# A four-layer recurrent kernel on one core: input products of four steps at once, carried to the gate bank through a ring of rows

## The chip, the cores and the metric

The kernel runs on one NeuronCore of a Trainium2 chip. The engines are named as in the profile: PE is TensorE (matmuls; PEld its weight loads), DVE is VectorE, ACT is ScalarE, POOL is GpSimd, and SP issues the DMAs. The metric is the device time of one execution in microseconds; lower is better.

## The reference

The input x has 16 sequences (B) of 512 steps (T) and 512 features (D). Four layers are added to it in turn. Cut to what matters:

```
x = x + L0(x, h0=cond)            # LSTM: a = x_t@Wx + b + h@Wh; c = sig(f)*c + sig(i)*tanh(g); h = sig(o)*tanh(c)
x = x + L1(x, cond)               # convolution of 16 taps over time, projections, a diagonal linear scan, projection Wo
x = x + L2(x, cond)               # per sequence a matrix base + A B^T of rank 8; L2 returns its x + out
x = x + L3(h0=cond, z=x)          # gate = sig(h@Wh.T + z_t@Wz.T + b); h = tanh(h*(1-alpha) + gate*z_t)
```

L0 and L3 are sequential: step t needs the h of step t-1. L1 and L2 work on 16 steps at a time.

## The kernel before

The 512 steps are cut into 32 chunks of S = 16 steps. All is unrolled in Python: `body(c, p)` of each engine runs over chunks c and steps s, n = 16c + s. The four layers are pipelined: while L0 does step n, L1 works on the chunk before, L2 on the ones before that, and L3 does step n - 48 - LAG, with LAG = 9. So 512 + 48 + 9 = 569 steps are run. In most of them L0 and L3 both take one step (a full step); the first 57 have L0 alone, the last 57 L3 alone.

Each float32 matrix is split into two bf16 parts, hi and lo. A step's products are of 16 batch rows, so the state or the input is the stationary operand (128x32: 16 columns hi, 16 columns lo) and the weights stream past it, 384 or 128 columns at a time. Four such matmuls, j = 0 to 3, write four strips of 32 partitions. Two PSUM banks take the sums: `p_fig` (384 columns, gates f, i, g of L0) and `p_og` (256 columns, gate o of L0 and the gate of L3).

The order of PE in one step, with the lines of the profile:

- `state_products`: wait for the hi part of the new h; L730 (16 matmuls of 384 columns, Wh lo); wait for its lo part; L735 (16, Wh hi). Now `p_fig` is complete and the step is turned over to DVE. Then L741 (32 matmuls of 128 columns: h into gate o) and L750 (32 of 128: h into L3's gate).
- `side_products`: a share of the products of L1 and L2, matmuls on the whole array with 256 columns (L641, L764), 108 in a chunk; none in steps 6 and 7, six to ten in the others.
- `input_products` of the next step: wait for ACT's preset of `p_fig`; L699 (32 matmuls of 384, x into f, i, g). Wait for the preset of `p_og`; L707 (32 of 128, x into o) and L716 (32 of 128, z into the gate).

A preset is ACT's copy of the bias into the bank, by which the next sums start (L512).

The order of DVE in a step is: its side work at the place START; `recurrences`: turn of `p_fig` (L1058), sum of its parts (L1061), turn of `p_og` (L1064), its sum (L1067), the products and the sum for c (L1071, L1076, L1081); side work at the place MID, while ACT forms tanh; then h in hi form (L1087), in full (L1090), in lo form (L1093), and a copy of it for L1 (L1098). Side work is taps of the convolution (L948; `TAPS_AT` says how many at which step and place), the scan of L1 in nine parts (`scan_step`; y in hi and lo form are L979 and L981), x2 and x3 tiles, and `v_step` (three parts, L995, L998, L1001, all at START of step 14).

ACT does in a step: preset of `p_fig` (after the turn), sigmoids, tanh (L545, L546, L552), preset of `p_og`, tanh of the new c (L560); then its side work: products of the convolution (`PRODS_AT`), splits into hi parts. POOL adds those products and forms lo parts.

SP loads x twice a chunk and stores the output, each wait in the order of its queue. In the first 26 steps the weights of L1 to L3 come in 20 loads of 1 MB through two buffers: SP issues load h (L344) when POOL is done with load h - 2, ACT splits it at step h + 2 (`background`, L576), POOL at step h + 3.

## Time and profile before

| | us |
|---|---|
| median of 3 runs | 3210.14 (3207.56 to 3212.03) |
| the profiled execution | 3196.66 |
| its span, first to last instruction | 3194.9 |

| engine | busy us | share of the span | instructions |
|---|---|---|---|
| PE | 2886.4 | 90% | 102314 |
| DVE | 2549.7 | 80% | 7696 |
| ACT | 1720.8 | 54% | 4801 |
| POOL | 1326.6 | 42% | 1578 |

The profiled execution is 13.5 us faster than the median of the timed runs; 1.8 us lie outside its span. Busy time of PE is modelled, since matmuls are pipelined: the distance from one start to the next tells more than the duration.

### The profile page before, as it was taken

The numbers are of one execution on the slowest core, as the hardware profiler recorded it, in microseconds if no ns is written. First come the engines' busy times: TensorE is split into PE (matmuls) and PEld (weight loads), VectorE is DVE, ScalarE is ACT, GpSimd is POOL, SyncE is SP. The second block draws the span as 40 slices with busy tenths as digits, with TensorE's granted clock in tenths as the row PEclk, the third lists the DMA queues.
The fourth block names the chain that finished last, engine by engine and source line by source line (L and its number), as shares of the span: only waits on it lengthen the run. The fifth ranks groups of instructions, "written<-read, shape, count | busy, mean of one in ns | idle before, by whom it ended". The sixth has DMA issues, their size and how long they took to land.

```text
span 3194.9 us, 222490 instructions
## 1 busy us (share of the span) xinstructions
PE 2886.4 (90%) x102314; PEld 2181.3 (68%) x102314; DVE 2549.7 (80%) x7696; ACT 1720.8 (54%) x4801; POOL 1326.6 (42%) x1578
## 2 busy tenths in 40 slices
PE   4778999999999999999999999999999999999765
PEld 3556677777777777777777777777777777777543
DVE  5768888878888888888888888888888788888854
ACT  4556655555555555555555555555555555555532
POOL 1654444444444343444334344444444444444520
PEclk9989999999999999999999999999999999999875
DMA  5420000000000000000000000000000000000000
GB/s 189 159 82 24 17 11 24 25 24 25 19 24 12 24 25 24 25 24 18 24 12 25 24 25 24 25 18 20 16 25 24 24 24 18 25 11 25 16 16 15
DMA packets 18970, 96.70 MB, mean 30 GB/s; under 512 B 2016, under 2 KB 2016, under 8 KB 14960
## 3 DMA queue, kind: packets, MB, share of 16 engines
q1 hardware_dynamic: 18032, 82.46, 7.2%
q8 instruction: 800, 13.11, 1.7%
q14 instruction: 138, 1.13, 0.1%
HBM read 65.68 MB, written 16.78 MB: 26 GB/s over the span
## 4 chain that ended last, share of the span: by engine, by line
PE 68%; DVE 19%; ACT 4%; issue 4%; DMA 2%; POOL 2%; DVEq 0%; SPq 0%; POOLq 0%; ACTq 0%
PE p_fig L699 18%; PE p_fig L730 9%; PE p_fig L735 8%; PE p_og L750 7%; PE p_og L707 6%; PE p_m L764 6%; PE p_og L716 5%; PE p_og L741 5%; PE p_proj L641 4%; DVE gates_turned L1058 2%; DMA stage<-pieces_dram 2%; DVE o_gate_turned L1064 1%; DVE p_conv L948 1%; DVE p_c_pre_g L1081 1%; ACT p_fig L512 1%
## 5 line engine op out<-in xcount | busy, mean ns | idle before, releaser
L387 POOL TENSOR_TENSOR conv<-conv,conv_products 128x256 f32<-128x256 f32 x960 | 678.3, 732 | 1409.1 <-DVE p_c_pre_g L1081 1409.1
L512 ACT ACTIVATE p_fig<-small_params 128x384 f32<-128x384 f32 x512 | 252.8, 494 | 811.7 <-DVE gates_turned L1058 803.9
L1058 DVE STREAM_TRANSPOSE gates_turned<-p_fig 128x384 f32<-128x384 f32 x512 | 297.0, 580 | 280.2 <-PE p_fig L735 274.2
L699 PE MATMUL p_fig<-wx_lo,x_split 128*32 128x384 bf16 x8192 | 432.9, 330 | 91.8 <-ACT p_fig L512 89.2
L730 PE MATMUL p_fig<-wh_lo,states_split 128*32 128x384 bf16 x8192 | 432.1, 327 | 3.3 <-issue 2.2
L735 PE MATMUL p_fig<-wh_hi,states_split 128*32 128x384 bf16 x8192 | 429.5, 326 | 3.5 <-issue 3.5
L699 PE MATMUL p_fig<-wx_hi,x_split 128*32 128x384 bf16 x8192 | 427.4, 328 | 0.7 <-issue 0.7
L530 ACT ACTIVATE conv_products<-stage,small_params 128x256 f32<-128x256 f32 x960 | 427.0, 498 | 1.7
L948 DVE SCALAR_TENSOR_TENSOR p_conv<-stage,small_params,p_conv 128x256 f32<-128x256 f32 x896 | 412.3, 480 | 0.0
L699 PEld LDWEIGHTS p_fig<-wx_lo,x_split 128*32 128x32 bf16 x8192 | 173.2, 96 | 259.1 <-ACT p_fig L512 118.9
L1064 DVE STREAM_TRANSPOSE o_gate_turned<-p_og 128x256 f32<-128x256 f32 (+1 forms) x569 | 239.5, 421 | 92.0 <-PE p_og L750 90.4
L552 ACT ACTIVATE p_o_one_leak_gate<-o_gate_sums 128x128 f32<-128x128 f32 (+1 forms) x569 | 153.6, 270 | 288.0 <-DVE o_gate_sums L1067 285.9
L735 PEld LDWEIGHTS p_fig<-wh_hi,states_split 128*32 128x32 bf16 x8192 | 231.2, 97 | 109.8 <-issue 5.3
L699 PEld LDWEIGHTS p_fig<-wx_hi,x_split 128*32 128x32 bf16 x8192 | 222.4, 98 | 116.0 <-issue 4.3
L560 ACT ACTIVATE stage<-p_c_pre_g 128x128 f32<-128x128 f32 (+1 forms) x569 | 151.6, 266 | 206.1 <-DVE p_c_pre_g L1081 201.7
L750 PE MATMUL p_og<-wg_wp_ws_wo_lo,states_split 128*32 128x128 bf16 x8192 | 225.4, 225 | 39.1 <-DVE states_split L1093 28.2
L750 PE MATMUL p_og<-wg_wp_ws_wo_hi,states_split 128*32 128x128 bf16 x8192 | 231.9, 225 | 30.2 <-issue 29.5
L716 PE MATMUL p_og<-base_wz_lo,z_split 128*32 128x128 bf16 x8192 | 215.9, 225 | 44.1 <-ACT p_og L512 42.8
L730 PEld LDWEIGHTS p_fig<-wh_lo,states_split 128*32 128x32 bf16 x8192 | 198.1, 97 | 65.4 <-issue 7.3
L368 POOL TENSOR_TENSOR z_split<-stage,z_split 128x256 bf16<-128x256 f32 (+1 forms) x144 | 138.5, 964 | 200.7 <-DVE p_c_pre_g L1081 200.7
L741 PE MATMUL p_og<-wh_hi,states_split 128*32 128x128 bf16 x8192 | 213.7, 219 | 6.4 <-issue 6.2
L741 PE MATMUL p_og<-wh_lo,states_split 128*32 128x128 bf16 x8192 | 214.7, 219 | 4.9 <-issue 4.2
(167 smaller groups left out, 6556.2 us busy)
## 6 DMA issues: line engine op xcount, KB each, us to landing
stage<-pieces_dram SPq DMA_DIRECT2D x20, 1024.0 KB, 5.2
x_in<-xT_dram SPq DMA_DIRECT2D x34, 512.0 KB, 4.4
x_res<-xT_dram SPq DMA_DIRECT2D x32, 512.0 KB, 3.5
out_dram<-stage SPq DMA_DIRECT2D x32, 512.0 KB, 3.1
stage<-pieces_dram SPq DMA_DIRECT2D x4, 2048.0 KB, 9.8
stage<-pieces_dram SPq DMA_DIRECT2D x1, 768.0 KB, 15.6
small_params<-small_dram SPq DMA_DIRECT2D x1, 620.0 KB, 3.6
x_res<-pieces_dram SPq DMA_DIRECT2D x1, 256.0 KB, 16.4
```

What stands on the lines that cost most here:

```text
L387: nc.gpsimd.tensor_tensor(t, t, prod[:, (n % RING) * C:(n % RING + 1) * C], ALU.add).then_inc(conv_add, 1)
L512: nc.scalar.activation(bank[:, lo % NA:lo % NA + hi - lo], sp[:, at + lo:at + hi], ACT.Copy).then_inc(done, 1)
L530: ins = nc.scalar.activation(prod[:, (n % RING) * C:(n % RING + 1) * C], src, ACT.Identity, scale=w)
L699: mm(rows(p_a, j, 0, NA), x_stat(pn, k, sn), gates(wx, a, k, j, 0, NA), start=False, stop=False, skip_group_check=True)
L716: mm(rows(p_b, j, P, P), z_stat(q, k, t), wzs(a, k, j), start=False, stop=False, skip_group_check=True)
L730: mm(rows(p_a, j, 0, NA), hs[:, k * HS:k * HS + 2 * B], gates(wh, 1, k, j, 0, NA), start=False, stop=False, skip_group_check=True)
L735: ins = mm(rows(p_a, j, 0, NA), hs[:, k * HS + B:k * HS + 3 * B], gates(wh, 0, k, j, 0, NA), start=False, stop=k == KT - 1, skip_group_che ...
L741: ins = mm(rows(p_b, j, 0, P), hs[:, k * HS + at:k * HS + at + 2 * B], gates(wh, a, k, j, NA, P), start=False, stop=a == 0 and k == KT - 1 ...
L750: ins = mm(rows(p_b, j, P, P), hs[:, (KT + k) * HS + at:(KT + k) * HS + at + 2 * B], wgs(a, k, j), start=False, stop=a == 0 and k == KT - ...
L948: ins = stt(tile(p_c if j < TAPS - 1 else conv, k), src, w, tile(p_c, k), ALU.mult, ALU.add)
L1058: nc.vector.transpose(tza[:, :], p_a[:, 0:NA]).then_inc(a_turn, 1)
L1064: nc.vector.transpose(tzb[:, lo * P:hi * P], p_b[:, lo * P:hi * P]).then_inc(b_turn, 1)
```

## The change

- The x part of gate o and the z part of L3's gate are no longer added step by step into `p_og`. `row_products` forms them for G = 4 steps at once: the stationary operand has 64 columns (16 batch rows of four steps), the weights stream 256 columns at a time, and two halves (h = 0, 1) write partitions 0 to 63 and 64 to 127 of a bank of their own, `p_rows`. Of the four hi and lo products three are left. One group is 48 matmuls, 12 in each step, begun six steps ahead (AHEAD). They stand between `side_products` and `input_products`.
- At n % 4 == 1 ACT copies `p_rows` (128x512) to `rows_out` (`hold_rows`), and SP issues 16 DMAs of 16 rows of 1 KB each to a ring of ENTRIES = 5 slots in SBUF, which hold the bias in their other rows (`move_rows`). ACT's preset of `p_og` now copies the ring's slot of that step (`preset_b`), after its four DMAs. PE waits for this preset only ahead of L741's products.
- x and z are split so that four steps of one batch row stand side by side. The stationary operand of L699 so takes every fourth element.
- LAG is 12, not 9.
- On DVE the copy of h, y hi and v hi go to ACT (`keep_state` at the end of the step, in step 15 at once). v lo is formed at MID of step 14, not at START. The taps, products and L2's products are placed anew, some of POOL's and ACT's work is moved by some steps.
- The 20 loads of the weights are issued by SP in its order of steps: load n - 2 at step n, behind that step's `move_rows`.

```diff
@@ -19,7 +19,10 @@
 N = 64
 TAPS = 16
 R = 8
-LAG = 9
+LAG = 12
+G = 4
+ENTRIES = 5
+AHEAD = 6
 EPS = 1e-5
...
-TAPS_AT = {(0, 1): 1, (1, 0): 2, (1, 1): 1, (2, 0): 1, (2, 1): 1, (3, 0): 2, (3, 1): 1, (4, 0): 2, (5, 0): 2,
-           (6, 0): 1, (7, 0): 1, (8, 0): 1, (8, 1): 1, (9, 1): 1, (10, 1): 1, (11, 0): 2, (11, 1): 1, (12, 0): 2,
-           (12, 1): 1, (13, 0): 2, (13, 1): 1, (14, 0): 1, (14, 1): 1, (15, 0): 2}
-PRODS_AT = {1: 3, 2: 2, 3: 2, 5: 3, 7: 4, 8: 4, 9: 4, 10: 1, 11: 1, 12: 1, 13: 4, 14: 3}
+SCAN_OPS = 8
+V_OPS = 2
+
+TAPS_AT = {(1, 0): 2, (1, 1): 1, (2, 0): 1, (2, 1): 1, (3, 0): 3, (3, 1): 1, (4, 0): 3, (5, 0): 1, (8, 0): 1, (8, 1): 1,
+           (9, 1): 1, (10, 1): 1, (11, 0): 3, (11, 1): 1, (12, 0): 3, (12, 1): 1, (13, 0): 2, (13, 1): 1, (14, 0): 1,
+           (15, 0): 2, (15, 1): 1}
+PRODS_AT = {1: 4, 2: 3, 3: 4, 5: 1, 7: 3, 8: 2, 9: 4, 10: 3, 11: 3, 13: 2, 14: 3}
...
         def x_stat(q, k, t):
-            at = ((q * KT + k) * S + t) * 2 * B
-            return x_s[:, at:at + 2 * B]
-
-        def z_stat(q, k, t):
-            at = ((q * S + t) * KT + k) * 2 * B
-            return z3_s[:, at:at + 2 * B]
+            at = ((q * KT + k) * S // G + t // G) * 2 * G * B + t % G
+            return x_s[:, at:at + 2 * G * B - G + 1:G]
+
+        def steps(t, q, half, k, first):
+            at = ((q * KT + k) * S // G + first // G) * 2 * G * B + half * G * B
+            return t[:, at:at + G * B]
+
+        def entry(n):
+            return ring[:, n % ENTRIES * NB:(n % ENTRIES + 1) * NB]
 
         h_v = hs[:, :].rearrange("p (k q b) -> p k q b", q=3, b=B)
...
+            def move_rows(m):
+
+                sync.wait_ge(rows_held, m // G + 1)
+                for t in range(G):
+                    for j in range(KT):
+                        at = j // 2 * G * B + t
+                        sync.dma_start(entry(m + t)[j * J:j * J + B, :],
+                                       rows_out[at:at + G * B - G + 1:G, j % 2 * NB:(j % 2 + 1) * NB]).then_inc(rows_moved[t], 16)
+
             for n in range(PLACES):
...
-                if has_l0(c) and not (isinstance(c, int) and c == 0):
-                    sync.wait_ge(win_done, KT * c)
-                    sync.dma_start(x_res[:, :], xT[c, :, :]).then_inc(res_loaded, 16)
-                if has_out(c):
-                    sync.wait_ge(out_done, 2 * (c - 3))
-                    sync.dma_start(outT[c - 4, :, :], hist3[:, p * S * W1:(p + 1) * S * W1]).then_inc(out_stored, 16)
-                if has_l0(c):
-                    sync.wait_ge(x_split_lo, 2 * (c + 2))
-                    sync.dma_start(x_in[:, :], xT[c + 2, :, :]).then_inc(x_loaded, 16)
+                for s in range(S):
+                    n = S * c + s
+                    if n % G == 1:
+                        m, (cm, sm) = n + G - 1, divmod(n + G - 1, S)
+                        if has_l0(cm) or has_l3(cm, sm):
+                            move_rows(m)
+                    if 4 <= n < BG_ALL + 2:
+                        background(n - 2)
+                    if s == 2 and c >= 1 and has_l0(c):
...
+            def preset_b(n):
+                act.wait_ge(rows_moved[n % G], 16 * KT * (n // G + 1))
+                nc.scalar.activation(p_b[:, 0:NB], entry(n), ACT.Copy).then_inc(b_bias, 1)
+
+            def hold_rows(m):
+                act.wait_ge(rows_mm, m // G + 1)
+                if m >= G:
+                    for t in range(G):
+                        act.wait_ge(rows_moved[t], 16 * KT * (m // G))
+                nc.scalar.activation(rows_out[:, :], p_rows[:, :], ACT.Copy).then_inc(rows_held, 1)
 
             act.wait_ge(banks_open, 1)
...
+            def keep_state(c, p, s):
+                act.wait_ge(h_split, 2 * (S * c + s) + 4)
+                at = slot_at(HIST0, p, s)
+                nc.scalar.activation(stage[:, at:at + W1], h_new[:, 0:W1], ACT.Copy).then_inc(h_f32, 1)
...
+            def row_products(n):
+
+                m, cm, sm = group_of(n)
+                piece = n + AHEAD - m
+                l0, l3 = has_l0(cm), has_l3(cm, sm)
+                if piece < 2 and not l0 or piece >= 2 and not l3:
+                    return
+                if m >= G and (piece == 0 or piece == 2 and not l0):
+                    pe.wait_ge(rows_held, m // G)
+                if piece < 2 and sm == 0:
+                    pe.wait_ge(x_split_lo, 2 * (cm + 1))
+                q, t = (cm % 2, sm) if piece < 2 else l3_at(cm % 2, sm)
+                if piece >= 2 and t == 0:
+                    pe.wait_ge(z3_lo, KT * (cm - 2) - (0 if piece == 3 else 2))
+                first = 2 * (piece % 2)
+                ins = None
+                for k in range(first, first + 2):
+                    for a, b in ((0, 0), (0, 1), (1, 0)):
+                        for h in range(2):
+                            out = p_rows[h * G * B:(h + 1) * G * B, :].rearrange("p (j x n) -> p j x n", j=2, x=2)
+                            start, stop = k == 0 and (a, b) == (0, 0), k == KT - 1 and a == 1
+                            if piece < 2:
+                                w = wx[a][:, k * KT * D:(k + 1) * KT * D].rearrange("p (j n) -> p j n", j=KT)
+                                ins = mm(out[:, :, 0], steps(x_s, q, b, k, t), w[:, 2 * h:2 * h + 2, NA:], start=start, stop=stop,
+                                         skip_group_check=True)
+                            else:
+                                at = KT * D + (k * KT + 2 * h) * P
+                                w = m1[a][:, at:at + 2 * P].rearrange("p (j n) -> p j n", j=2)
+                                ins = mm(out[:, :, 1], steps(z3_s, q, b, k, t), w, start=start, stop=stop, skip_group_check=True)
+                if piece == 3 or piece == 1 and not l3:
...
                             ins = mm(rows(p_a, j, 0, NA), hs[:, k * HS + B:k * HS + 3 * B], gates(wh, 0, k, j, 0, NA),
                                      start=False, stop=k == KT - 1, skip_group_check=True)
                     ins.then_inc(a_mm, 1)
+                pe.wait_ge(b_bias, n + 1)
+                if l0:
...
-                    ins = nc.vector.tensor_copy(y_s[0][:, :], y[:, :])
                 else:
+                    dve.wait_ge(y_hi, c - 1)
                     ins = tt(y_s[1][:, :], y[:, :], y_s[0][:, :], ALU.subtract)
                 ins.then_inc(scan_op, 1)
...
                        parts_at(0, h3_at, lo, hi).rearrange("p x (k b) -> p x k b", b=B), ALU.mult).then_inc(h_split, 1)
+                    if n > 0:
+                        dve.wait_ge(h_f32, min(n, T))
                     tt(parts_of(h_new, 2)[:, lo:hi], og_v[:, lo:hi], parts_at(0, h3_at, lo, hi), ALU.mult).then_inc(h_made, 1)
                     dve.wait_ge(h_made, n + 1)
                     dve.wait_ge(h_split, 2 * n + 3)
@@ -1094,8 +1207,6 @@
                        parts_of(h_new, 2)[:, lo:hi].rearrange("p x (k b) -> p x k b", b=B),
                        h_v[:, lo * KT:hi * KT, 1, :].rearrange("p (x k) b -> p x k b", k=KT),
                        ALU.subtract).then_inc(h_split, 1)
-                    if l0:
-                        nc.vector.tensor_copy(stage[:, h0_at:h0_at + W1], h_new[:, 0:W1]).then_inc(h_f32, 1)
```

The rest of the diff moves operations from one step to another, as said above, and fits sizes and layouts.

## Rows read from the trace of the kernel before

**Rows 1.** Busy time by engine, windows view, 416 full steps (26 chunks): us, then each engine's busy us.

```profile
498.48:2890.04 2391.56, 2275.89 (x82697) 1732.16 (x82685) 1976.57 (x5929) 1319.28 (x3719) 1008.23 (x1250) 1.00 0.07 22
```

**Rows 2.** Timeline, DVE: a turn of `p_fig` starts each step (start, duration; chunk 30, steps 6 to 10, 13 to 15).

```profile
2834.79 0.58 DVE L1058 STREAM_TRANSPOSE gates_turned<-p_fig 128x384 f32<-128x384 f32 x1 [0.53 <-PE p_fig L735]
...
2840.52 0.57 DVE L1058 STREAM_TRANSPOSE gates_turned<-p_fig 128x384 f32<-128x384 f32 x1
...
2847.01 0.57 DVE L1058 STREAM_TRANSPOSE gates_turned<-p_fig 128x384 f32<-128x384 f32 x1
...
2851.93 0.58 DVE L1058 STREAM_TRANSPOSE gates_turned<-p_fig 128x384 f32<-128x384 f32 x1
...
2857.18 0.58 DVE L1058 STREAM_TRANSPOSE gates_turned<-p_fig 128x384 f32<-128x384 f32 x1 [0.40 <-PE p_fig L735]
...
2873.19 0.58 DVE L1058 STREAM_TRANSPOSE gates_turned<-p_fig 128x384 f32<-128x384 f32 x1 [0.68 <-PE p_fig L735]
...
2879.64 0.57 DVE L1058 STREAM_TRANSPOSE gates_turned<-p_fig 128x384 f32<-128x384 f32 x1
...
2884.56 0.58 DVE L1058 STREAM_TRANSPOSE gates_turned<-p_fig 128x384 f32<-128x384 f32 x1
...
2890.04 0.58 DVE L1058 STREAM_TRANSPOSE gates_turned<-p_fig 128x384 f32<-128x384 f32 x1 [1.14 <-PE p_fig L735]
```

**Rows 3.** Timeline, PE, one full step with six side products (step 9 of chunk 30).

```profile
2852.37 0.40 PE L750 MATMUL p_og<-wg_wp_ws_wo_hi,states_split 128*32 128x128 bf16 x16
...
2852.70 0.28 PE L641 MATMUL p_m<-y_hi,wg_wp_ws_wo_hi 64*128 64x256 bf16 x1
...
2853.26 0.27 PE L641 MATMUL p_m<-y_hi,wg_wp_ws_wo_lo 64*128 64x256 bf16 x1
...
2853.45 0.83 PE L699 MATMUL p_fig<-wx_lo,x_split 128*32 128x384 bf16 x16
...
2854.76 0.40 PE L707 MATMUL p_og<-wx_lo,x_split 128*32 128x128 bf16 x16
...
2855.66 0.82 PE L730 MATMUL p_fig<-wh_lo,states_split 128*32 128x384 bf16 x16
...
2856.96 0.40 PE L741 MATMUL p_og<-wh_lo,states_split 128*32 128x128 bf16 x16
```

**Rows 4.** Timeline, DVE, steps 7 and 8: y in lo form, and h in lo form.

```profile
2845.43 1.27 DVE L981 TENSOR_TENSOR y_lo<-v_bt,y_hi 64x256 bf16<-64x256 f32 x1
...
2850.57 0.29 DVE L1093 TENSOR_TENSOR states_split<-p_o_one_leak_gate,states_split 128x128 bf16<-128x128 f32 x1
```

**Rows 5.** Waits over the 416 full steps: us in total, times, longest.

```profile
PE p_og L750 <- issue: 37.2, 68, 1.2
```

**Rows 6.** Groups of instructions by form: count, busy us, mean ns.

```profile
L948 DVE SCALAR_TENSOR_TENSOR p_conv<-stage,small_params,p_conv 128x256 f32<-128x256 f32 x896 | 412.3, 480 | 0.0
...
L1098 DVE COPY stage<-p_o_one_leak_gate 128x64 f32<-128x64 f32 x512 | 110.0, 215 | 0.0
```

**Rows 7.** Timeline, ACT, steps 5 and 6 of chunk 0: it waits for the weights' loads.

```profile
80.55 0.22 ACT L560 ACTIVATE stage<-p_c_pre_g 128x64 f32<-128x64 f32 x1 [0.24 <-DVE p_c_pre_g L1081]
...
83.00 1.06 ACT L576 ACTIVATE conv_hi<-stage 128x1024 bf16<-128x1024 f32 x1 [2.23 <-DMA stage<-pieces_dram]
...
91.21 2.00 ACT L576 ACTIVATE z_split<-stage 128x1024 bf16<-128x1024 f32 x2 [4.57 <-DMA stage<-pieces_dram]
```

**Rows 8.** Timeline, SP at the start: four issues lie between the starts of these two.

```profile
1.17 0.42 SPq L321 DMA_DIRECT2D conv_products<-cond_dram  x1
...
3.05 0.43 SPq L328 DMA_DIRECT2D stage<-pieces_dram  x1
```

**Rows 9.** DMA issues of the page: count, size, us from issue to landing.

```profile
stage<-pieces_dram SPq DMA_DIRECT2D x20, 1024.0 KB, 5.2
```

**Rows 10.** Timeline, DVE, two of the last steps, in which L3 runs alone.

```profile
3183.13 0.32 DVE L1064 STREAM_TRANSPOSE o_gate_turned<-p_og 128x128 f32<-128x128 f32 x1 [1.24 <-PE p_og L750]
...
3186.78 0.32 DVE L1064 STREAM_TRANSPOSE o_gate_turned<-p_og 128x128 f32<-128x128 f32 x1 [1.24 <-PE p_og L750]
```

More of the change, by code:

```diff
@@ L86 @@
 N_PIECES = 7 + 2 * KT
+LAST_GROUP = (T + 3 * S + LAG + G - 1) // G
 def cond_resid_kernel(nc, xT, cond_row, small, pieces, outT):
@@ L329, in _ @@
                     sync.dma_start(x_res[:, 0:D], pieces[6, :, (KT - 1) * D:KT * D]).then_inc(w1_in, 16)
+            sync.wait_ge(ring_open, 1)
+            for e in range(ENTRIES):
+                for j in range(KT):
+                    sync.dma_start(entry(e)[j * J + B:(j + 1) * J, :],
+                                   small[j * J:j * J + B, SMALL["bias"].start + NA:SMALL["bias"].stop]).then_inc(bias_in, 16)
             sync.wait_ge(x_split_lo, 2)
@@ L333, in _, with background @@
             sync.wait_ge(piece_split, PLACES)
-            for h in range(BG_ALL):
+            move_rows(0)
+            def background(h):
                 if 2 <= h < BG_W2 + 2:
@@ L459, in body @@
-                    if s in (12, 13) and has_out(c):
-                        output(c, p, s, s - 12)
-                    if s == 11 and has_z(c):
-                        pool.wait_ge(x2_hi, c - 1)
-                        for half in range(2):
-                            cols = slice(half * HALF, (half + 1) * HALF)
-                            low(x2_s[1][:, cols], x2[:, cols], x2_s[0][:, cols], x2_lo)
-                    if s in (12, 13) and has_l0(c):
-                        x_low(c + 2, 1 - p, s - 12)
+                    conv_adds(c, adds[early:])
@@ L508, in _, with preset_a @@
             act.wait_ge(setup_dve, SETUP_DVE)
-            def preset(bank, lo, hi, done):
+            def preset_a():
                 at = SMALL["bias"].start
-                nc.scalar.activation(bank[:, lo % NA:lo % NA + hi - lo], sp[:, at + lo:at + hi], ACT.Copy).then_inc(done, 1)
+                nc.scalar.activation(p_a[:, 0:NA], sp[:, at:at + NA], ACT.Copy).then_inc(a_bias, 1)
+            def preset_b(n):
[4 more added lines that the diff above has]
+                if m >= G:
+                    for t in range(G):
+                        act.wait_ge(rows_moved[t], 16 * KT * (m // G))
+                nc.scalar.activation(rows_out[:, :], p_rows[:, :], ACT.Copy).then_inc(rows_held, 1)
             act.wait_ge(banks_open, 1)
-            preset(p_a, 0, NA, a_bias)
-            preset(p_b, NA, NA + NB, b_bias)
+            preset_a()
+            hold_rows(0)
+            act.wait_ge(bias_in, 16 * KT * ENTRIES)
+            preset_b(0)
             def conv_products(c, p, taps):
@@ L553, in recurrences @@
                     if next_l0 or next_l3:
-                        preset(p_b, NA, NA + NB, b_bias)
+                        preset_b(n + 1)
                     q, t = l3_at(p, s)
@@ L605, in body @@
                                              ACT.Copy).then_inc(win_hi, 1)
+                    if s == 7 and has_z(c):
+                        act.wait_ge(scan_op, SCAN_OPS * (c - 2) + 7)
+                        nc.scalar.activation(y_s[0][:, :], y[:, :], ACT.Copy).then_inc(y_hi, 1)
                     if s == 10 and has_z(c):
@@ L622, in body @@
                                              ACT.Copy).then_inc(halo_moved, 1)
+                    if s == 13 and has_z(c):
+                        act.wait_ge(v_op, V_OPS * (c - 2) + 1)
+                        nc.scalar.activation(v_s[0][:, :], vm[:, :], ACT.Copy).then_inc(v_hi, 1)
                     if s == 15 and has_mid(c):
@@ L627, in body @@
                         nc.scalar.activation(conv_s[0][:, :], conv[:, :], ACT.Copy).then_inc(conv_hi, 1)
+                    if s < 15 and has_l0(c):
+                        keep_state(c, p, s)
             iterations(body)
@@ L700, in input_products @@
                                    stop=False, skip_group_check=True)
-                if l0 or l3:
-                    pe.wait_ge(b_bias, 1 if first else n + 2)
-                if l0:
-                    for a in (1, 0):
-                        for k in range(KT):
-                            for j in range(KT):
-                                mm(rows(p_b, j, 0, P), x_stat(pn, k, sn), gates(wx, a, k, j, NA, P), start=False,
-                                   stop=False, skip_group_check=True)
@@ L1036, in side_work @@
                         x2_tile(c, p, 2 * (s - 9) + 1)
-                    if (s, place) == (14, START):
-                        for n in range(V_OPS):
-                            v_step(c, n)
+                    if s == 14:
+                        v_step(c, place)
                 if has_z(c, 1):
-                    if s in X3_AT and place == (MID if s == 6 else START):
+                    if s in X3_AT and place == (MID if s in (0, 6) else START):
                         x3_tile(c, 1, 1 - p, X3_AT[s])
```

179 lines of the change are left out of this document (106 added, 73 removed).

## The prediction, as made before the changed kernel was run

> **What bounds the kernel.** I read the windows view over the 26 chunks in which every step is full, then the timelines of DVE and PE in one chunk, then the waits. In the windows view PE is busy 2275.89 of 2391.56 us (95%), DVE 1976.57 (83%), ACT 1319.28 (55%), and the clock is granted in full [rows 1]. A chunk takes 2391.56 / 26 = 91.98 us. So PE sets the pace in most steps; the reader should find out in which it does not.
>
> A turn of `p_fig` starts every step. From turn to turn, chunk 30 has 5.73 us in step 6, 6.49 in 7, 4.92 in 8, 5.25 in 9, 6.45 in 13, 4.92 in 14, 5.48 in 15 [rows 2]. PE's own path in step 9 is, from start to start: x into f, i, g 1.31; x into o and z into the gate 0.90; Wh 1.30; h into o and into the gate four times 0.22, or 0.89; the six side products 0.86 [rows 3]. The sum, 5.26, is the step: PE sets it. The side products are 0.11 us apart and 0.20 go with the change from strips of 32 columns to the whole array and back (the L641 run starts 0.11 after L750's 0.22 are over, L699 starts 0.08 after the last's 0.11) [rows 3]. With eight products that gives 5.48, which is step 15; with nine 5.59, with ten 5.70.
>
> Steps 6 and 7 have no side products and would take PE 4.40. DVE sets them: before the turn that ends step 7 stand y hi, y lo and a tap, and y lo starts only 4.91 us after the turn [rows 2, 4]. Step 13 has the three parts of v. The shortest step, 4.92, is the loop itself: in step 8 the lo form of h is ready 3.85 us after the turn [rows 2, 4], and the rest is the last products and the signals. Summed by these lengths, a chunk takes 5.48 x 3 + 5.59 x 2 + 5.70 + 5.73 + 6.49 + 4.92 + 5.26 x 3 + 5.48 + 6.45 + 4.92 + 5.48 = 88.6. The other 3.4 us are not on any engine's list. The waits have one group that fits: PE at L750, released by nothing, 37.2 us in 68 times in these 26 chunks, up to 1.2 us each [rows 5]. It comes at the end of long runs of 128-column matmuls, each with its own weight load, so I read it as PE running out of instructions; the steps stretched by it are in the mean and not in the shortest lengths.
>
> **The change, part by part.**
>
> PE, removed: L707 and L716, 0.90 us a full step [rows 3]. Added: 12 matmuls of 256 columns. The trace has no strip of 64 columns. From below: two strips side by side give 12 x 0.11 / 2 = 0.66, as the four strips of 32 do (16 matmuls of 384 columns in 0.655 us are 0.041 each, a quarter of the 0.165 that 384 columns need at 0.11 per 256) [rows 3]. From above: no overlap, 1.32. I take 0.66, since the nearest rows overlap in full. Between side products and this block stands one more change of width, 0.11 by the same rows. So a PE-set step changes by -0.90 + 0.66 + 0.11 = -0.13, much less than the removed 0.90. Without side products the path would be 4.36, below the loop's 4.92.
>
> The Trainium skill speaks against the change at this place: TensorEngine Tiling (Array Packing), Key Properties, says that a change of the tiling mode, not just of the tile, drains TensorE. The trace agrees, with 0.11 and 0.08 us [rows 3]; by rule and row the block costs up to 0.31 of changes where none stood in steps 6 and 7.
>
> The number of side products per step also moves: after it is nine in steps 0, 2, 5 and 15, eight in 1, 3, 4, 12, 13 and 14, six in 8 to 11. PE-set lengths are then 5.46, 5.35 and 5.13.
>
> DVE: the copy of h goes (0.215 [rows 6]; it stood beside the chain, and frees perhaps 0.1 of START). Step 6 loses the tap that stood last at START of 7 (0.48 with overlap [rows 6]): 5.73 - 0.37 = 5.36. Step 7: y lo can start when h lo is out, near 3.9 instead of 4.91, so 6.49 - 0.99 = 5.50; y hi on ACT runs meanwhile. Step 13 becomes PE-set, 5.35. Step 14 pays: v lo, about y lo's 1.27 [rows 4], stands at MID, where a tap of 0.48 is hidden now, so some 0.7 is added to the loop: 5.6. Steps 10 and 11 get three taps at START: 3.85 + 3 x 0.43 = 5.15.
>
> Sum after: 5.46 x 4 (0, 2, 5, 15) + 5.35 x 5 (1, 3, 4, 12, 13) + 5.36 + 5.50 + 4.92 + 5.13 + 5.15 x 2 + 5.6 = 85.4. That is -3.2 a chunk.
>
> PE's instructions: 64 of some 199 matmuls in a step (82697 / 416 [rows 1]) go and 12 come, 26% fewer, and the run of 128-column matmuls ahead of L750 is cut to its own 64. From nothing gained to all 3.4 us gained, I take 1.5, somewhat over the 26% share. Steady part: -4.7 x 28 chunks = -131, and -3 in the two chunks before them, where scan and v also weigh on DVE.
>
> The wait for the preset of `p_fig`, which PE has in steps without side work, disappears behind the 0.66 us block; that is in the lengths above. The new wait of PE ahead of L741 is for a preset made a step earlier. Behind it are L741, L750, the side products and then everything; it costs nothing as long as the rows are in the ring. Rows held in step n - 3 at some 3.6 us (the copy of 512 columns about 0.6, since 1024 take 1.06 [rows 7], on ACT, which is 55% busy) are wanted in step n - 1 at 2.2: 9 us. SP's issues stand (3.05 - 1.17) / 4 = 0.47 us apart [rows 8], so the first four are out in 1.9 and landed within the 5.2 that a 1 MB load takes [rows 9]: covered with 2 us to spare. A whole group is 16 x 0.47 = 7.5 of SP's 21 us. It becomes the bound at 1.3 us each.
>
> The 20 weight loads lose. Load h = n - 2 is now issued behind the moves of step n, and when n % 4 = 1 these begin only after ACT's step n. In step 5, ACT is done with tanh at 80.77 and waits until 83.00 for the load [rows 7]. Now SP can issue it only at 80.77 + 0.6 + 7.5 = 88.9, and it lands 5.2 later [rows 9], near 94.1: 11.1 us late, with all of ACT's next step behind it. Step 6 waited 4.57 for its own load [rows 7], which now comes close behind and gives some of it back: 6.5 to 11. I take 7.5, at n = 5, 9, 13, 17 and 21: +38 (bounds 15 and 55).
>
> LAG 12: three more steps at the end, 3.65 us each [rows 10], and three full steps that become steps of L0 alone; how much shorter these are no row here shows, and between nothing and 1 us each I take 0.7: +9. Start: 24 row products before the first step: +3.
>
> The sum: -131 - 3 + 38 + 9 + 3 = -84. Against the profiled execution, 3196.66, that is 3112.7; the median of the timed runs is 0.42% above it, so 3126.
>
> **The rivals.**
>
> A, the forecast: 3126, its own range 3085 to 3165. Chance 0.50.
>
> B, all of the 3.4 us goes and the loads' stalls overlap down to 15 us: 3126 - 53 - 23 = 3050; half of it 3088. For it: the runs ahead of L750 are halved. Against: step 6 got back at most 4.57. Chance 0.12.
>
> C, ACT or the loop takes half of the steady gain: ACT gets `keep_state`, a quarter of `hold_rows`, y hi and v hi, some 0.4 us a step (0.215 for the copy [rows 6], a quarter of 0.6, the rest for the other two) on 3.17 [rows 1], and its list of step 3 (four products and the three of the scan) is longer than the room between tanh and the next preset. Then -2.3 a chunk: 3126 + 65 = 3191; as a band 3165 to 3203. Chance 0.18.
>
> D, the other side: the strided weight load. L699 now loads its 32 columns from every fourth element. In the dense groups a load and its matmul pass in 0.22 / 16 = 14 ns, in L699 they may take 41 [rows 3]. So up to three times slower it is hidden, and beyond that it sets L699: at four times 32 x (55 - 41) = 0.45 us a step on PE's path, x 512 = +230, so 3356. Nothing in this trace loads with a stride. Chance 0.08. SBUF - State Buffer of the Trainium skill, Door 1: The DMA port swizzle, says that accesses run at full rate with two hits or more to each 16-byte line; every fourth bf16 is two hits, so by it there is no price, and no row here shows it.
>
> E, the two halves of 64 columns do not overlap: +0.66 a step, 3126 + 338 = 3464. The strips of 32 overlap, hence 0.04.
>
> F, the change's rows come late or the loads cost the upper bound and more, so that what the steps gain is paid back: from another 84 us, which is 0.19 us of waiting at each of 448 presets of `p_og`. 3205 to 3260. Chance 0.08.
>
> **How the numbers follow.** The likeliest is A, 3126. The range leaves out D, E and most of F above (0.17) and the far end of B below: 3075 to 3200. About 0.2%, some 6 us, is what a measurement of this kernel can tell from no change. Faster: A, nearly all of B and most of C, 0.79. Within: the edges of C and F, 0.05. Slower: 0.16.
>
> **What would show it.** Chunks of 87.3 us from turn to turn instead of 91.98. Step 7 near 5.5, step 13 near 5.35, step 14 longer than before, near 5.6. The block of 12 matmuls 0.66 us from start to start, L699 still 1.31. The wait at L750 for nothing down by half. No wait of PE at L741 for the preset and none of ACT for the moves. ACT's waits for the weights' loads in steps 5, 9, 13, 17 and 21 near 10 us each. Wrong would make it: L699 above 1.31 (D), the block at 1.3 (E), ACT sigmoids starting late after the turn (C), SP issues slower than 1 us (F).

## The result, and the profile after

The changed kernel takes 3070.83 us, the median of 4 runs (3069.75 to 3071.76), beside 3209.39 for 4 runs of the kernel before (3207.56 to 3212.03). The ratio is 0.9568, 95% interval [0.9551, 0.9584]: faster by 4.3%. The forecast was 3126, with 3085 to 3165 for its own case and 3075 to 3200 over all cases. The sign is right, and the time lies 4 us below the wider range.

The windows view of the 416 full steps after, in the columns of [rows 1]:

```profile
557.79:2762.11 2204.32, 2184.58 (x61061) 1610.35 (x61052) 1836.94 (x5460) 1529.82 (x4291) 1028.68 (x1249) 1.00 0.11 35
```

A chunk takes 2204.32 / 26 = 84.78 us instead of 91.98, where 87.3 was forecast. PE is busy 99% of it, and it has 26% fewer matmuls. The stretch starts at 557.79 instead of 498.48: 59 us are lost before it. Both differences are larger than forecast, and only the first is good.

The timeline of DVE, the turns of `p_fig` that start steps 6 to 10 and 13 to 15 of chunk 30, and that of the next chunk's step 0, answers to [rows 2]:

```profile
2709.78 0.58 DVE L1169 STREAM_TRANSPOSE gates_turned<-p_fig 128x384 f32<-128x384 f32 x1 [0.72 <-PE p_fig L844]
2714.75 0.58 DVE L1169 STREAM_TRANSPOSE gates_turned<-p_fig 128x384 f32<-128x384 f32 x1
2719.71 0.58 DVE L1169 STREAM_TRANSPOSE gates_turned<-p_fig 128x384 f32<-128x384 f32 x1 [0.34 <-PE p_fig L844]
2724.86 0.58 DVE L1169 STREAM_TRANSPOSE gates_turned<-p_fig 128x384 f32<-128x384 f32 x1 [0.46 <-PE p_fig L844]
2730.02 0.58 DVE L1169 STREAM_TRANSPOSE gates_turned<-p_fig 128x384 f32<-128x384 f32 x1 [0.47 <-PE p_fig L844]
...
2745.88 0.58 DVE L1169 STREAM_TRANSPOSE gates_turned<-p_fig 128x384 f32<-128x384 f32 x1 [0.28 <-PE p_fig L844]
2751.25 0.58 DVE L1169 STREAM_TRANSPOSE gates_turned<-p_fig 128x384 f32<-128x384 f32 x1 [0.74 <-PE p_fig L844]
2756.63 0.58 DVE L1169 STREAM_TRANSPOSE gates_turned<-p_fig 128x384 f32<-128x384 f32 x1 [0.70 <-PE p_fig L844]
2762.11 0.58 DVE L1169 STREAM_TRANSPOSE gates_turned<-p_fig 128x384 f32<-128x384 f32 x1 [1.58 <-PE p_fig L844]
```

Steps 6 and 7 last 4.97 and 4.96 now (they were 5.73 and 6.49), step 8 5.15 (4.92), step 13 5.37 (6.45), step 14 5.38 (4.92). Only steps 6 and 7 are left to the loop (PE waits 0.38 us in each for the hi part of h); in the others PE does not wait, and its own path sets them. The wait at h's last products (L750, now L861) that nothing releases, 37.2 us before [rows 5], is not found in these steps any more, where half of it was forecast.

The timeline of PE at the end of step 10, with the new block (L819) between the last side product (L735) and x's part of f, i, g (L793), answers to [rows 3]:

```profile
2731.35 0.27 PE L735 MATMUL p_proj<-conv_hi,wg_wp_ws_wo_lo 128*128 128x256 bf16 x1
2731.55 0.41 PE L819 MATMUL p_rows<-wx_hi,x_split 128*64 128x256 bf16 x4
2731.79 0.28 PE L819 MATMUL p_rows<-wx_lo,x_split 128*64 128x256 bf16 x2
2731.90 0.39 PE L819 MATMUL p_rows<-wx_hi,x_split 128*64 128x256 bf16 x4
2732.12 0.28 PE L819 MATMUL p_rows<-wx_lo,x_split 128*64 128x256 bf16 x2
2732.33 0.85 PE L793 MATMUL p_fig<-wx_lo,x_split 128*32 128x384 bf16 x16
2733.00 0.82 PE L793 MATMUL p_fig<-wx_hi,x_split 128*32 128x384 bf16 x16
2733.65 0.82 PE L839 MATMUL p_fig<-wh_lo,states_split 128*32 128x384 bf16 x16
```

The block passes in 2732.33 - 2731.55 = 0.78 us with its exit; 0.66 for the twelve matmuls and 0.12 for the change of width. The side product ahead of it starts at 2731.35 and takes 0.11, so the entry costs 0.09. L793 takes 1.32, where L699 took 1.31. All three are close to the forecast (0.66 for the twelve, 0.11 for one more change of width, 1.31).

The weights' loads, in the timelines of ACT and then of SP (its queue) in chunk 0, step 5, which answer to [rows 7]:

```profile
84.62 0.60 ACT L586 ACTIVATE rows_out<-p_rows 128x512 f32<-128x512 f32 x1
101.89 1.06 ACT L650 ACTIVATE conv_hi<-stage 128x1024 bf16<-128x1024 f32 x1 [16.68 <-DMA stage<-pieces_dram]
```

```profile
85.24 11.31 SPq L357 DMA_DIRECT2D row_ring<-rows_out  x16
96.60 1.05 SPq L387 DMA_DIRECT2D stage<-pieces_dram  x2
```

SP waits for the copy of ACT, issues 16 moves in 11.31 us, 0.71 each, and only then the load. ACT stands 16.68 us; in steps 9, 13, 17 and 21 it stands 15.96, 16.17, 15.33 and 15.88, where near 10 was forecast. The turns of `p_fig` that start steps 6, 7 and 8 of chunk 0, before and then after:

```profile
82.86 0.58 DVE L1058 STREAM_TRANSPOSE gates_turned<-p_fig 128x384 f32<-128x384 f32 x1 [0.48 <-PE p_fig L735]
90.99 0.58 DVE L1058 STREAM_TRANSPOSE gates_turned<-p_fig 128x384 f32<-128x384 f32 x1 [0.16 <-PE p_fig L735]
96.93 0.58 DVE L1058 STREAM_TRANSPOSE gates_turned<-p_fig 128x384 f32<-128x384 f32 x1 [0.47 <-PE p_fig L735]
```

```profile
87.98 0.58 DVE L1169 STREAM_TRANSPOSE gates_turned<-p_fig 128x384 f32<-128x384 f32 x1 [1.81 <-PE p_fig L844]
109.80 0.57 DVE L1169 STREAM_TRANSPOSE gates_turned<-p_fig 128x384 f32<-128x384 f32 x1
114.14 0.58 DVE L1169 STREAM_TRANSPOSE gates_turned<-p_fig 128x384 f32<-128x384 f32 x1 [0.45 <-PE p_fig L844]
```

The moves themselves land in 1.8 us, and ACT waits for them 6.0 us in the whole run, in 572 presets:

```profile
L579 ACT ACTIVATE p_og<-row_ring 128x256 f32<-128x256 f32 x572 | 212.2, 371 | 6.0 <-DMA row_ring<-rows_out 6.0
...
row_ring<-rows_out SPq DMA_DIRECT2D x2288, 16.0 KB, 1.8
```

From turn to turn the difference of the two profiled executions is made up so (us, after less before):

| part of the run | forecast | measured |
|---|---|---|
| up to the first turn | +3 | +2.4 (51.15 to 53.54) |
| chunks 0 and 1 | +38 | +68.3 (197.3 to 265.6) |
| chunks 2 to 4 | -7.7 | -11.4 |
| chunks 5 to 30, lengths of the steps | -83 | -100 |
| chunks 5 to 30, beyond the shortest lengths | -39 | -88 |
| from chunk 31 on | +4.3 | +0.3 |
| sum | -84 | -128 |

"Beyond the shortest lengths" is the chunk's mean less the sum of each step's shortest length: 91.98 - 88.52 = 3.46 before, 84.78 - 84.69 = 0.09 after; below it is called the excess. Another 12 us of the gap to 3126 come from carrying over the 0.42% by which the median stood above the profiled execution; after it stands 0.04% above.

Chunks 0 and 1 in the windows view, before and then after (the third number from the end is the granted clock of PE):

```profile
51.15:248.43 197.28, 145.13 (x4633) 103.79 (x4625) 136.56 (x379) 107.09 (x267) 114.98 (x77) 0.95 0.32 107
53.54:319.14 265.60, 160.28 (x3810) 104.27 (x3814) 129.18 (x348) 118.77 (x307) 114.87 (x77) 0.80 0.28 97
```

So while ACT stands and PE waits with it, the granted clock was 0.80 on average instead of 0.95. How much of the 68 us the clock makes, no run separates; in the version with the moves spread, below, it is 0.90 and only 1 us is lost.

### The profile page after: what moved, and what is told of

Same layout as the page of the kernel before. It is cut to its first block, busy times and chain, and to the rows that moved or that the text cites. A ratio compares the mean times of both kernels' runs of the same rounds, so it can differ in the third digit from the quotient of the medians.

```text
span 3067.2 us, 172176 instructions
## 1 busy us (share of the span) xinstructions
PE 2786.4 (91%) x75690; PEld 2028.6 (66%) x75690; DVE 2387.7 (78%) x7140; ACT 1992.9 (65%) x5529; POOL 1351.1 (44%) x1578
## 3 DMA queue, kind: packets, MB, share of 16 engines
q14 instruction: 161, 1.32, 0.1%
## 4 chain that ended last, share of the span: by engine, by line
PE 76%; DVE 10%; ACT 5%; DMA 3%; issue 2%; POOL 2%; SPq 2%; DVEq 0%; POOLq 0%; ACTq 0%
PE p_fig L793 19%; PE p_fig L839 11%; PE p_fig L844 10%; PE p_og L861 7%; PE p_m L875 7%; PE p_rows L824 6%; PE p_og L852 6%; PE p_rows L819 5%; PE p_proj L735 4%; DMA stage<-pieces_dram 3%; SPq L357 2%; DVE gates_turned L1169 2%; PE p_m L735 1%; DVE o_gate_turned L1175 1%; DVE c_pre_g L1192 1%
## 5 line engine op out<-in xcount | busy, mean ns | idle before, releaser
L793 PE MATMUL p_fig<-wx_lo,x_split 128*32 128x384 bf16 x8192 | 440.8, 336 | 93.1 <-ACT p_fig L575 93.0
L793 PE MATMUL p_fig<-wx_hi,x_split 128*32 128x384 bf16 x8192 | 430.0, 330 | 0.0
L606 ACT ACTIVATE conv_products<-stage,small_params 128x256 f32<-128x256 f32 x960 | 415.5, 493 | 0.0
L793 PEld LDWEIGHTS p_fig<-wx_lo,x_split 128*32 128x32 bf16 x8192 | 198.7, 112 | 240.5 <-ACT p_fig L575 100.2
L839 PEld LDWEIGHTS p_fig<-wh_lo,states_split 128*32 128x32 bf16 x8192 | 214.1, 98 | 172.8 <-DVE states_split L1198 70.8
L793 PEld LDWEIGHTS p_fig<-wx_hi,x_split 128*32 128x32 bf16 x8192 | 243.3, 108 | 95.9 <-issue 6.0
L636 ACT ACTIVATE stage<-c_pre_g 128x128 f32<-128x128 f32 (+1 forms) x572 | 172.0, 301 | 206.8 <-DVE c_pre_g L1192 202.2
L861 PE MATMUL p_og<-wg_wp_ws_wo_lo,states_split 128*32 128x128 bf16 x8192 | 211.0, 225 | 97.6 <-DVE states_split L1206 97.6
L1182 DVE TENSOR_TENSOR fc_hl_ig_gz<-sig_f_i,c_pre_g 128x128 f32<-128x128 f32 x512 | 153.3, 299 | 96.4 <-ACT c_pre_g L622 89.3
L861 PEld LDWEIGHTS p_og<-wg_wp_ws_wo_lo,states_split 128*32 128x32 bf16 x8192 | 143.9, 99 | 114.2 <-DVE states_split L1206 113.2
L579 ACT ACTIVATE p_og<-row_ring 128x256 f32<-128x256 f32 x572 | 212.2, 371 | 6.0 <-DMA row_ring<-rows_out 6.0
L861 PE MATMUL p_og<-wg_wp_ws_wo_hi,states_split 128*32 128x128 bf16 x8192 | 212.2, 225 | 0.0
```

Source lines behind the costliest of these rows:

```text
L579: nc.scalar.activation(p_b[:, 0:NB], entry(n), ACT.Copy).then_inc(b_bias, 1)
L606: ins = nc.scalar.activation(prod[:, (n % RING) * C:(n % RING + 1) * C], src, ACT.Identity, scale=w)
L793: mm(rows(p_a, j, 0, NA), x_stat(pn, k, sn), gates(wx, a, k, j, 0, NA), start=False, stop=False, skip_group_check=True)
L839: mm(rows(p_a, j, 0, NA), hs[:, k * HS:k * HS + 2 * B], gates(wh, 1, k, j, 0, NA), start=False, stop=False, skip_group_check=True)
L861: ins = mm(rows(p_b, j, P, P), hs[:, (KT + k) * HS + at:(KT + k) * HS + at + 2 * B], wgs(a, k, j), start=False, stop=a == 0 and k == KT - ...
```

## The experiments

The kernel before took between 3187 and 3247 us on the chips of these runs, so times are compared on one chip only. Where two kernels do the same in a step, its shortest length repeats to 0.02 us on all of them, and the excess of the kernel before, taken again with LAG = 12, is 3.7 instead of 3.5.

**The loads ahead of the moves.** In the changed kernel SP issues the load of a step first:

```
+                    if 4 <= n < BG_ALL + 2:
+                        background(n - 2)
                     if n % G == 1:
...
-                    if 4 <= n < BG_ALL + 2:
-                        background(n - 2)
```

> The changed kernel, with one edit: at a step with both, SP issues the weight load first and the 16 moves of the rows behind it. Theory 1 (the 68 us that the first two chunks lost come from the load standing behind the moves): the stalls of ACT at steps 5, 9, 13, 17 and 21 fall from some 16.7 to some 2 to 5 us each, the first two chunks go from 265.6 back to 200 to 215 us, the time to 3010 to 3020. Theory 2 (the moves are then late, as they stand behind a load that waits for POOL): ACT waits for the moves ahead of the preset of p_og, and less than half of the 68 us comes back, 3040 or more.

3031.88 us (4 runs), 0.9467 [0.9453, 0.9481] of the kernel before; chunks 0 and 1 take 225.5 us instead of 265.6, the steady chunk 84.8 as before the edit. So 40 of the 68 us go with the order inside these steps. The rest stays, because the load of the next step still stands behind the 16 moves:

```profile
84.94 11.62 SPq L357 DMA_DIRECT2D row_ring<-rows_out  x16
96.61 0.58 SPq L387 DMA_DIRECT2D stage<-pieces_dram  x1
```

**The moves spread.** Each step issues its load and then the four moves of one row set:

```
-            def move_rows(m):
+            def move_rows(m, only=None):
...
-                for t in range(G):
+                for t in range(G) if only is None else (only,):
...
+                    if n >= 1:
+                        r = (n - 1) % G
+                        m, (cm, sm) = n - r + G - 1, divmod(n - r + G - 1, S)
+                        if has_l0(cm) or has_l3(cm, sm):
+                            move_rows(m, r)
```

> The changed kernel with SP's moves spread: in each step one load (if there is one) and then the four moves of one step's rows, instead of 16 moves at once every fourth step. Theory 1 (what is left of the loss in the first two chunks, 225.5 against 197.2 us with the load ahead of the moves, is the next load behind all 16 moves): the first two chunks take 200 to 210 us, the time is 3005 to 3018. Theory 2 (the rest is the changed order of ACT and POOL there): 220 or more, 3026 or more. Steady chunks stay 84.8 in both, unless a move now comes late for its preset.

3005.60 us (4 runs), 0.9417 [0.9387, 0.9447]. Chunks 0 and 1 take 198.3 us against 197.3 before: all but 1 us of the loss is gone, as the timeline of SP shows where 11 us of moves stood:

```profile
85.84 2.39 SPq L357 DMA_DIRECT2D row_ring<-rows_out  x4
89.35 0.33 SPq L387 DMA_DIRECT2D stage<-pieces_dram  x1
89.72 2.80 SPq L357 DMA_DIRECT2D row_ring<-rows_out  x4
```

**What lengthened y lo.** In the kernel before, POOL forms the lo of the window for u (named `conv_lo` in the trace) in step 7, in two halves. The edit puts it in steps 8 and 9, one half each:

```
-                    if s == 7 and has_mid(c):
+                    if s in (8, 9) and has_mid(c):
                         pool.wait_ge(win_hi, c)
-                        for half in range(2):
+                        for half in (s - 8,):
```

> The kernel before, with one edit: POOL forms the lo part of the window in steps 8 and 9, not both halves in step 7. Theory 1 (DVE operations whose operands all lie in SBUF stand still while POOL works): y hi falls from 0.97 to about 0.3, y lo from 1.27 to 0.42, step 7 from 6.49 to 5.1 to 5.3, a chunk by 1.2 to 1.5 us, the time to 3165 to 3175. Theory 2 (these durations are the operations' own, and they are shorter in the changed kernel for another reason): step 7 stays 6.49 and the time 3209 within 6 us.

3195.28 us (10 runs), 0.9971 [0.9957, 0.9984]. The groups by form of this kernel, with the mean in ns after the busy time:

```profile
L1061 DVE TENSOR_TENSOR fig_sums<-gates_turned 128x192 f32<-128x192 f32 x512 | 239.2, 467 | 17.7
...
L981 DVE TENSOR_TENSOR y_lo<-v_bt,y_hi 64x256 bf16<-64x256 f32 x32 | 13.4, 418 | 1.1
...
L979 DVE CAST y_hi<-v_bt 64x256 bf16<-64x256 f32 x32 | 8.8, 276 | 0.0
```

y lo took 1238 ns before and y hi 922. Step 7 falls from 6.51 to 5.02, but steps 8, 9 and 10 grow from 4.93, 5.39, 5.43 to 5.46, 5.72, 6.07, and three things in the trace make it up. The sum of the parts (L1061), which stands in the chain of the state, took 397 ns before by its line of the same view and takes 467 now: it is the one operation of DVE's in these steps that is lengthened, where POOL's lo form runs beside it, as in step 10 of chunk 30:

```profile
2852.64 1.16 POOL L368 TENSOR_TENSOR conv_lo<-stage,conv_hi 128x512 bf16<-128x512 f32 x1
2853.07 0.94 DVE L1061 TENSOR_TENSOR fig_sums<-gates_turned 128x192 f32<-128x192 f32 x1
```

In the full chunks its mean is 0.92 us in step 9 and 1.11 in step 10, where it took 0.36. PE waits 14.8 us in the 26 chunks, 0.6 a chunk, for the lo form, which now comes later. And step 8, whose start was late before, is now set by PE's path (5.26 in step 9). The durations are what was expected, the time is not: 1.5 us a chunk won in one step, 1.5 given back in the next three; the mean chunk is 91.79.

**The other direction.** In the changed kernel three of the four products that ACT makes in step 9 are made in step 5, so that POOL adds more of them in step 6, beside the scan on DVE:

```
-PRODS_AT = {1: 4, 2: 3, 3: 4, 5: 1, 7: 3, 8: 2, 9: 4, ...
+PRODS_AT = {1: 4, 2: 3, 3: 4, 5: 4, 7: 3, 8: 2, 9: 1, ...
```

> The changed kernel with four products of the convolution in step 5 and one in step 9, instead of one and four, so that POOL adds four in step 6, beside DVE's scan. Theory 1 (a DVE operation on SBUF stands still while POOL works): the scan takes 1.1 instead of 0.683 us, and step 6 is 0.3 to 0.5 longer than 4.96. Theory 2 (the scan is shorter for another reason): 0.68 and 4.96.

3100.91 us (1 run). The scan of this kernel, by form:

```profile
L1091 DVE TENSOR_TENSOR_SCAN state<-decay_tile,v_bt 64x256 f32<-64x256 f32 x32 | 36.5, 1142 | 1.1
```

It took 683 ns. Steps 6 and 7 grow from 4.96 and 4.97 to 5.30 and 5.49, the chunk from 84.78 to 85.67. The scan can account for step 6 alone. In step 7 it is again the sum of the parts (L1172) that lies beside POOL and takes 0.93 us on average instead of 0.36, so more than the scan was lengthened.

**The stall released by nothing, its place.** In the kernel before, the side products follow the input products. The instructions are the same, but L750 is reached after the state products alone, and PE waits for the preset of `p_fig` within the run of short matmuls:

```
                     state_products(c, s)
-                    side_products(c, s)
                     input_products(c, p, s, False)
+                    side_products(c, s)
```

> The kernel before with the same instructions on PE, but side_products behind input_products, so that the 128-column products into p_og of one step are parted from the next ones by side products also. Theory 1 (PE starves in long dense stretches of short matmuls, from L707 to L750): the mean chunk less the sum of its steps' shortest lengths falls from 3.4 us to under 1.5, and the wait for nothing at L750 from 37.2 us to under 15. Theory 2 (the number of instructions sets it, wherever they stand): it stays between 3 and 4. The steps themselves get longer, since PE then waits for the preset of p_fig in each, by 0.3 us or so.

3356.73 us (1 run): slower for the preset's wait, which the side products had covered: PE waits for it in 415 of the 416 full steps, and they grow by 0.5 us. The mean chunk is 96.57 and the sum of the shortest steps 96.35, so an excess of 0.2 us is left of 3.5. Waits of this kernel, whole run (us, times, longest):

```profile
PE p_fig L699 <- ACT p_fig L512: 298.2, 511, 5.2
...
PE p_og L750 <- issue: 4.0, 11, 0.9
```

The kernel before, whole run:

```profile
PE p_og L750 <- issue: 39.7, 74, 1.2
```

**The stall, fewer instructions.** The kernel before without z's products into the gate (L716): `for a in (1, 0):` becomes `for a in ():`, 32 of some 199 matmuls a step. L3's gate so lacks its z part.

> The kernel before without the 32 matmuls of L716, so that L3's gate lacks its z part. Steps that PE sets get 0.45 us shorter, to the loop's 4.92 at the least. Theory 1 (dense stretches of short matmuls starve PE): the stretch from L707 to L750 has 32 short ones fewer, and the mean chunk exceeds the sum of its shortest steps by under 1 us instead of 3.4. Theory 2 (the excess goes with the number of instructions, 16% fewer): 2.7 to 3.2.

2999.19 us (1 run); mean chunk 84.92, sum of the shortest steps 84.15: an excess of 0.8 us is left. Its waits:

```profile
PE p_og L750 <- issue: 2.3, 8, 0.5
```

**The stall brought back.** The changed kernel with 32 more matmuls of 128 columns a step ahead of those that end h's part (the lo part of L3's weights three times), `for a, at in ((1, 0), (1, 0), (1, 0), (0, B)):`.

> The changed kernel with 32 more matmuls of 128 columns in each step, a second and third time the lo part of Wg (so L3's gate is not the reference's): the dense run ahead of the side products is 96 matmuls, not 64. Theory 1 (PE starves in dense stretches of short matmuls): steps longer by 0.45, and beside it the mean chunk exceeds the sum of the shortest steps by 0.5 to 3 us, with waits for nothing in this run. Theory 2 (only the stretch from L707 over the Wh products to L750 is long enough, or the starving had another cause that the change removed): the excess stays 0.1, as in the changed kernel.

3308.26 us (1 run); mean 92.18, shortest 91.83: 0.35 us against 0.09 without them, less than expected. Its waits:

```profile
PE p_og L852 <- issue: 1.8, 2, 1.3
PE p_og L861 <- issue: 1.7, 6, 0.4
```

**The halves of 64 columns.** The row products twice over, `for a, b in ((0, 0), (0, 1), (1, 0), (0, 0), (0, 1), (1, 0)):`.

> The changed kernel with every row product issued twice (the sums are then not the reference's): 24 matmuls of 64 x 256 a step instead of 12. Theory 1 (the halves of 64 columns overlap): PE-set steps are longer by 0.64 to 0.66, steps 6 and 7 by 0.1 or so more than PE's spare time of 0.4 leaves, 0.25. Theory 2 (E, no overlap): 1.3. The excess over the shortest steps stays 0.1, since 256-column matmuls take few instructions.

3344.22 us (1 run). The steps that PE sets grow by 0.65 (5.49 to 6.14, 5.16 to 5.81), so twelve more cost 0.65, half of the 1.32 that they would take one after the other.

**The strided weight load.** x's 64 columns contiguous instead of every fourth, so the rows of x go to the wrong steps:

```
-            at = ((q * KT + k) * S // G + t // G) * 2 * G * B + t % G
-            return x_s[:, at:at + 2 * G * B - G + 1:G]
+            at = ((q * KT + k) * S // G + t // G) * 2 * G * B + t % G * 2 * B
+            return x_s[:, at:at + 2 * B]
```

> The changed kernel with the stationary operand of L699's successor (L793) taken from 32 neighbouring elements, not every fourth (wrong elements, so the sums are not the reference's). Theory 1 (a strided load is hidden, D does not hold): steps and chunks stay within 0.2 us of 84.8 a chunk; at most 0.02 us a step come back, as the first group of L793 is 0.67 from start to start, not 0.655. Theory 2 (the stride costs in each load): 1 us a chunk or more comes back.

3065.52 us (1 run), chunk 84.58 against 84.78. The stride is worth 0.2 us a chunk.

**The lag alone.** The kernel before with `LAG = 12`.

> The kernel before with LAG = 12 alone. Theory 1, as predicted: three steps of 3.65 us at the end less what three full steps save, +7 to +11, 3216 to 3220. Theory 2: three steps more in which the layers are spread differently change nothing or more than 15 us.

3213.64 us (7 runs), 1.0025 [1.0009, 1.004]: 8 us by the ratio (3 to 13 by its interval), with 315.2 instead of 304.8 us from the start of chunk 31 on.

**A version that beats both.** The spread moves, and four side products moved from step 5 into step 6, where PE had room:

```
-         ... 5: [(3, 6, 15)]}
+         ... 5: [(3, 6, 11)], 6: [(3, 11, 15)]}
```

> As spread, and four of step 5's nine side products are moved to step 6, which has none. Theory 1 (step 6 is set by the loop of the state, 4.96 us, and PE waits in it, so the four cost nothing there): step 5 falls by 4 x 0.107 to 5.06, step 6 stays within 0.1 of 4.96, a chunk 84.8 to 84.3 or 84.45, the time 10 to 14 us below spread. Theory 2 (the change of width and the delay of the preset cost as much as is saved, or x3 at MID of step 6 waits): within 4 us of spread.

2994.37 us (4 runs, 2990.13 to 2998.08), 0.9386 [0.935, 0.9423]. Step 5 goes from 5.49 to 5.05 and step 6 stays at 4.97; the chunk takes 84.36. Times 26 that is 11 us, the difference of the two medians. By the ratios it is 1.9% faster than the changed kernel (0.9386 / 0.9568 = 0.981), 1.6% of it from the spreading (0.9417 / 0.9568 = 0.984).

## Why the prediction was right in direction and short in size

**What bounds the kernel** held. So did the lengths of the steps that PE sets: 5.49, 5.38 and 5.15 measured for 5.46, 5.35 and 5.13. The block was right in each of its terms: 0.66 for the products, 0.21 for two changes of width where one of 0.08 stood before [rows 3]. "so a PE-set step changes by -0.13": it changed by -0.11 where the number of side products stayed. (The "up to 0.31" for the changes in steps 6 and 7 counts three, where only the two around the block occur there; the sum does not use it.) The rule of TensorEngine Tiling (Array Packing) in the Trainium skill, Key Properties, that a change of mode drains TensorE, agrees: 0.09 in and 0.12 out.

**First mis-sized term: "From nothing gained to all 3.4 us gained, I take 1.5".** All but 0.1 us a chunk went, 88 us in the 26 chunks instead of 39. The estimate scaled the stall with the number of instructions. The runs show that it isn't proportional: 32 matmuls fewer of 199 take 2.7 of 3.5 us away (no_z), the same instructions in another order 3.2 (side_last), and 32 more in the changed kernel bring back only 0.3. What goes with it is how long PE has run small matmuls without a pause when it reaches the last of h's products. Counted in the kernels from the last side or row product, or from the preset's wait, that run has 192 matmuls before (excess 3.5 us), 160 in no_z (0.8) and in longer_run (0.35), 128 in the changed kernel (0.1) and 96 in side_last (0.2). Equal counts give unequal values, so the count is not all, and these kernels differ in more than this. That PE lacks instructions there is an inference from these runs; no row shows the supply of instructions itself, and the cause stays open.

**Second: the lengths of steps 6, 7 and 14 (5.36, 5.50 and 5.6; measured 4.96, 4.96 and 5.38).** The working took y lo's 1.27 as the duration of y lo, and v lo's as about the same. It is the duration beside POOL. In the timeline of POOL in the kernel before, the two halves of the window's lo run from 2844.09 to 2846.42, and y lo starts at 2845.43 and ends at 2846.70 [rows 4]:

```profile
2844.09 2.33 POOL L368 TENSOR_TENSOR conv_lo<-stage,conv_hi 128x512 bf16<-128x512 f32 x2
```

The change moves y lo, v lo and the scan out of the way of POOL's work, and by form they now take:

```profile
L1091 DVE TENSOR_TENSOR_SCAN state<-decay_tile,v_bt 64x256 f32<-64x256 f32 x32 | 21.9, 683 | 1.1
L1096 DVE TENSOR_TENSOR y_lo<-v_bt,y_hi 64x256 bf16<-64x256 f32 x32 | 13.1, 408 | 0.1
L1114 DVE TENSOR_TENSOR lora_v_lo<-conv,lora_v_hi 128x256 bf16<-128x256 f32 x32 | 13.4, 418 | 0.0
```

In the kernel before, by form:

```profile
L981 DVE TENSOR_TENSOR y_lo<-v_bt,y_hi 64x256 bf16<-64x256 f32 x32 | 39.6, 1238 | 1.1
L1001 DVE TENSOR_TENSOR lora_v_lo<-conv,lora_v_hi 128x256 bf16<-128x256 f32 x32 | 37.1, 1160 | 1.1
L975 DVE TENSOR_TENSOR_SCAN state<-decay_tile,v_bt 64x256 f32<-64x256 f32 x32 | 36.5, 1140 | 1.1
```

A third of the time for y lo and v lo, 0.6 of it for the scan. split_moved (1238 to 418 in the old kernel) and adds_beside_scan (683 to 1142 in the new one) show it in both directions. Both also show that what POOL works beside can be an operation of the chain itself: the sum of the parts went from 0.36 to about 1 us in the steps where POOL's work was put. SBUF - State Buffer of the Trainium skill, Who interferes with whom, says that a VectorE instruction with two inputs in SBUF contends with a GpSimd instruction that reads SBUF, and that the one that comes second is blocked until the other is done. These rows agree: y lo, 0.41 by itself, ends 0.28 us after POOL's second half. The prediction should have weighed that rule: it makes 1.27 us suspect as soon as the POOL row is laid beside it. Step 8 went the other way, 5.15 for 4.92: the working left it to the loop, as it was while step 7 ended late, and PE sets it now. Over the sixteen steps the difference is 0.6 us a chunk, 17 us.

**Third: "I take 7.5 ... +38 (bounds 15 and 55)".** The mechanism is as written, load behind moves behind ACT; it cost 68, outside the bounds. The price of an issue came from the loads at the start, 0.47 us [rows 8], and a move of 16 KB takes SP 0.71: 11.31 instead of 7.5 for a group. ACT stood 16.68 us, where the working has it stand from 81.4 to 94.1, 12.7; the 3.8 us by which the issues are longer make nearly all of that. And the next step gave less back than was taken. ACT did not wait for its load, but from turn to turn the step is 1.6 us shorter than before (4.34 for 5.94) after one that is 13.7 longer (21.82 for 8.13): 12.1 for the two, where 7.5 was taken. Over the five such pairs it is 56 of the 68. loads_first, which frees one load of each group, returns 40 us, and spread, which frees all, 67.

**How far the errors cancel.** The forecast was 55 us too high. The excess adds 49 to that, the steps' lengths 17, the carried 0.42% 12 and the small terms 8; the loads take 30 off. The miss would have been 86 us, had the loads cost what was forecast.

**Small terms.** Start +2.4 for +3. The lag +8 alone (lag_12) for +9; in the changed kernel the part from chunk 31 on came out at +0.3 where +4.3 was forecast, so the shorter steps there nearly pay for it. The moves never bind: 6.0 us of ACT's waits in all.

**The rivals.** B, all of the 3.4 us and cheap stalls, was right in its first half and wrong in its second. Its 3050 is 21 us off, nearer than A's 3126, and that is luck: its loads were 53 us too cheap, and the lengths of the steps, the 0.42% and the small terms, which it shares with A, some 37 too dear. Its "half of it", 3088, is 17 us off by the same kind of luck. C was not seen: ACT is busy 1529.82 us of 2204.32 in the stretch, and PE sets fourteen of the steps. D falls with contiguous: 0.2 us a chunk, not 7. The sentence of the Trainium skill (SBUF - State Buffer, Door 1: The DMA port swizzle) that accesses run at full rate with two hits or more to each 16-byte line agrees to within this 0.2. E falls with rows_twice. F was half there, in the loads, and did not come near to deciding.

## What to carry to other kernels

A duration from a profile is the duration beside its neighbours: before one is carried to a new place, look at what POOL does in the old place and in the new; and when POOL's work is moved, look at which operations of the critical chain it comes to lie beside. A stall that nothing releases, at the end of a dense run of small matmuls, need not shrink in proportion to their number; here breaking the run removed nearly all of it. When many small transfers are put on a queue that also carries large loads, count each issue, and spread them so that no load stands behind a group.
